# The start of a fused audio-tower block: roots of the lag network written into padded rows, the values' weights split on another engine, and a new order of the first stage

## The chip, the cores and the metric

The kernel runs on the 8 cores of one Trainium2 chip. Each core has a TensorE (matrix products; PE in the profile), a VectorE (DVE), a ScalarE (ACT), a GpSimd (POOL) and a SyncE (SP) that issues transfers; they have their own instruction streams and meet through semaphores. Every core handles 4 of the 32 sequences with a full copy of the weights, and no core talks to another. The time of a run is the device time in microseconds (us) of the slowest core, so a core that is late in one place alone sets it.

## The reference

Input is x of 32 sequences, 375 steps, 128 features. Three parts follow one another:

```python
h = causal_filter(x)                    # per sequence and feature, 128 taps, a decay from sigmoid(x_last @ W + b) -> 248 steps
z = layernorm(h)
u, v = silu(z @ Wu.T + bu), silu(z @ Wv.T + bv)            # 384 channels each
a = rpe_net(lags)                       # 496 lags through the lag network, no dependence on x
h = h + (u * circular_conv(v, a)) @ Wo.T + bo
g = softmax(layernorm(h) @ Wg + bg)     # top 2 of 8 experts, mixed
h = h + sum_e g_e * (relu(layernorm(h) @ W1_e + b1_e) @ W2_e + b2_e)
```

The lag network is `h = idx*Wp + bp`, then three times `h = relu(h / (rms(h) + 1e-8)) @ Wl + bl`, then one last such division with `@ Wr + br`. The kernel does not divide between the layers: it keeps h times its root mean square, so that the bias of a layer is multiplied by the accumulated scale, and divides once at the end.

## The kernel before

The work of a core is one straight program per engine, written out by hand; the order of the lines is the order of execution on that engine, and the `wait_ge` calls are the only thing that ties the engines together. Features lie on the 128 partitions, and a half `t` of the core's sequences (2 sequences, 496 positions) is one tile. Products that must be accurate are made of three: a high part and a low part of both factors (`split_product`). Low parts of weights come from a negated copy to which a transfer adds the original (`accum_op=ALU.add`).

The first 23 us hold, side by side:

- the causal filter: VectorE's `conv_start` and `conv_rest` (scans, lines 1143 to 1153) of halves 0 and 1, and `conv_out` on ScalarE (880, 882) and VectorE (1160, 1162), which gives `ht`;
- the lag network on TensorE: `net_mean` (488) takes the mean square of a half of the lags, ScalarE's `net_rms_row` (864) its root into `n_rms`, VectorE's `net_scale_row` (1131, 1134) builds the accumulated scale `n_scale`, TensorE's `net_layer` (494) and `net_bias` (501) add weights and bias into one bank, and ScalarE's `net_in` (868, 869) makes square and relu for the next layer. The last layer is `net_last` (510), `net_last_bias` (516) and `net_last_scale` (526), which turns the scale into a column; after it come `t_sq`, `t_rms`, `t_g` and `t_fold` on ScalarE and VectorE, and `lag_spectrum` (560) on TensorE;
- the first layer norm: `centred` (533), ScalarE's `norm_in` (888) and `norm_keep` (891), `variance` (539), `norm_rms` (896), VectorE's `norm_rstd` and `norm_spread`, `spread_rstd` (549), `norm_xn` (1195), ScalarE's `norm_hi` (901), VectorE's `norm_lo` (1199);
- the splitting of the weights of u and v (`uv_sb` into `uv_hi` and `uv_lo`, 768 columns, 373 to 376) and of `wr` (380 to 383) by GpSimd.

`keep_busy(n)` (471) issues n products whose result nobody reads. Then `v_chunk` (589 to 592), `spectrum`, `forward` (464 to 466), `u_chunk`, `inverse` and the experts follow. The buffers `w1_raw` (the first expert weights, 2 MB) lie over tiles of the first stage, so SyncE issues their four transfers (302) only after the splits: `sp.wait_ge(uv_lo_done, 16)` and `sp.wait_ge(wr_lo_done, 16)`. ScalarE reads the first of them in `w1_high(0)` (873, 874), which stands ahead of `eo_high(1)` (938), `w1_high(1)` and `v_silu(4)` to `v_silu(7)` (945). `u_chunk(0)` of TensorE waits for the fifth of those (`v_act` at 5), as it writes the bank that `v_silu(4)` reads.

Of the kernel before, what the change touches and what calls it, by code (L numbers as in the profile page):

```python
# [19 lines left out]
NB = 2  # L20
# [26 lines left out]
R_BL, R_BR, R_END = 0, 3 * P, 3 * P + CH  # L47
# [3 lines left out]
def build(nc, x, start, lagw, uv, uv_first, wo, rows, w1, w2, lag_dft, fwd_parts, inv_parts, out):  # L51
    comb_dram = nc.dram_tensor("comb_dram", [T, NE * GROUPS, HALF], F32).ap()

    with ExitStack() as ctx:
# [15 lines left out]
        mean_col = sb("mean_col", [P, 1])  # L70
# [47 lines left out]
        n_rms = in_sbuf(net)("n_rms", [1, LAGS])  # L118
# [4 lines left out]
        n_scale = [fb(f"n_scale{l}", [P, LAGS]) for l in range(2)]  # L123
# [24 lines left out]
        def second_weights(half):  # L148
# [51 lines left out]
        lagw0_in, uv_in, vb_in, bu_in = sem("lagw0_in"), sem("uv_in"), sem("vb_in"), sem("bu_in")  # L200
# [55 lines left out]
        NORM_BANKS = (2, 5)  # L256
        VAR_BANKS = (6, 3)
        UV_BANKS = (6, 7, 4, 5)
        V_BANKS = (4, 6, 7, 4) + UV_BANKS
# [6 lines left out]
        def variance_of(t):  # L266
            return bank[VAR_BANKS[t]][0:HALF, 0:GROUPS]

# [16 lines left out]
        def _(sp):  # L285
            sp.dma_start(start_sb[:], start).then_inc(start_in, 16)
            sp.dma_start(lagw_sb[:, 0:2 * P], lagw[:, 0:2 * P]).then_inc(lagw0_in, 16)
            sp.dma_start(xt[0][:], x[:, 0:NB, :]).then_inc(x_in[0], 16)
            sp.dma_start(uv_sb[16:P], uv[16:P]).then_inc(uv_in, 16)
            sp.dma_start(uv_sb[1:16], uv[1:16]).then_inc(uv_in, 16)  # L290
            sp.dma_start(uv_sb[0:1], uv_first[1:2]).then_inc(uv_in, 16)
            sp.dma_start(lagw_sb[:, 2 * P:M_END], lagw[:, 2 * P:M_END]).then_inc(lagw_in, 16)
            for t in range(1, T):
                sp.dma_start(xt[t][:], x[:, NB * t:NB * t + NB, :]).then_inc(x_in[t], 16)
            sp.dma_start(lag_table[:], lag_dft).then_inc(lag_dft_in, 16)
# [41 lines left out]
        def _(pool):  # L337
            pool.iota(idx_i[:, 0:LO], pattern=[[1, LO]], base=0, channel_multiplier=0).then_inc(iota_done, 1)
            pool.iota(idx_i[:, LO:LAGS], pattern=[[-1, LO]], base=0, channel_multiplier=0).then_inc(iota_done, 1)
            pool.memset(mean_col[:], 1.0 / D).then_inc(consts, 1)  # L340
            pool.memset(centre[:], -1.0 / D).then_inc(consts, 1)
            pool.memset(ident[:], 0.0).then_inc(consts, 1)
            pool.memset(ones[:], 1.0).then_inc(consts, 1)
            pool.memset(half_neg[:], -0.5).then_inc(consts, 1)
            pool.wait_ge(consts, 5)
            pool.affine_select(out=centre[:], in_=centre[:], compare_op=ALU.not_equal, fill=1.0 - 1.0 / D,
                               base=0, pattern=[[-1, P]], channel_multiplier=1).then_inc(picked, 1)
            pool.affine_select(out=ident[:], in_=ident[:], compare_op=ALU.not_equal, fill=1.0,
                               base=0, pattern=[[-1, P]], channel_multiplier=1).then_inc(picked, 1)
            pool.iota(iota_i[:], pattern=[[0, GROUPS], [1, NE]], base=0, channel_multiplier=0).then_inc(iota_done, 1)  # L350
            pool.memset(two_ones[:].bitcast(F32), 0.0).then_inc(padded, 1)
            pool.memset(vb_pad[:].bitcast(F32), 0.0).then_inc(padded, 1)
            pool.wait_ge(padded, 2)
            pool.memset(two_ones[0:1].bitcast(F32), 1.0).then_inc(padded, 1)
            pool.memset(two_ones[LOW_ROW:LOW_ROW + 1].bitcast(F32), 1.0).then_inc(padded, 1)

            pool.wait_ge(start_in, 16)
            pool.wait_ge(padded, 4)
# [16 lines left out]
            pool.dma_start(uv_lo[:], uv_sb[:], accum_op=ALU.add).then_inc(uv_lo_done, 16)
            pool.tensor_copy(uv_hi[:], uv_sb[:]).then_inc(uv_hi_done, 1)
            pool.wait_ge(x_in[1], 16)
            pool.dma_start(fwd_hl[:], fwd_parts).then_inc(fwd_hl_in, 16)
            pool.wait_ge(lagw_in, 16)
            pool.tensor_scalar(wr_lo, lagw_sb[:, M_R:M_R + CH], -1.0, None, ALU.mult).then_inc(wr_neg_done, 1)  # L380
            pool.wait_ge(wr_neg_done, 1)
            pool.tensor_copy(wr_hi, lagw_sb[:, M_R:M_R + CH]).then_inc(wr_hi_done, 1)
            pool.dma_start(wr_lo, lagw_sb[:, M_R:M_R + CH], accum_op=ALU.add).then_inc(wr_lo_done, 16)
# [41 lines left out]
            pool.wait_ge(rows_in, 16)  # L425
# [35 lines left out]
        def _(pe):  # L461
# [22 lines left out]
            MS, HW = (bank[0], bank[4]), (bank[1], bank[5])  # L484

            def net_mean(l, h):
                pe.wait_ge(net_sq, 2 * l + h + 1)
                pe.matmul(MS[h][0:1, 0:LO], mean_col[:], n_sq[:, half_of(h)], start=True, stop=True).then_inc(net_ms, 1)  # L488

            def net_layer(l, h):  # L490
                pe.wait_ge(net_relu, 2 * l + h + 1)
                if l == 0:
                    pe.wait_ge(lagw0_in, 16)
                pe.matmul(HW[h][:, 0:LO], lagw_sb[:, M_L0 + P * l:M_L0 + P * l + P], n_relu[:, half_of(h)],  # L494
                          start=True, stop=False)

            def net_bias(l, h):
                if l == 0:
                    pe.wait_ge(rows_in, 16)
                pe.wait_ge(net_scale, 2 * l + h + 1)  # L500
                pe.matmul(HW[h][:, 0:LO], row_sb[:, R_BL + P * l:R_BL + P * l + P], n_scale[l % 2][:, half_of(h)],
                          start=False, stop=True).then_inc(net_hw, 1)

            def net_last(h):

                pe.wait_ge(net_relu, 5 + h)
                if h == 0:
                    pe.wait_ge(lagw_in, 16)
                for q in (2 * h, 2 * h + 1):
                    pe.matmul(HW[0][0:HALF, P * q:P * q + P], n_relu[:, HALF * q:HALF * q + HALF],  # L510
                              lagw_sb[:, M_L0 + 2 * P:M_L0 + 3 * P], start=q == 0, stop=False, skip_group_check=True)

            def net_last_bias(h):
                pe.wait_ge(net_scale, 5 + h)
                for q in (2 * h, 2 * h + 1):
                    mm = pe.matmul(HW[0][0:HALF, P * q:P * q + P], n_scale[0][:, HALF * q:HALF * q + HALF],
                                   row_sb[:, R_BL + 2 * P:R_BL + 3 * P], start=False, stop=q == LQ - 1,
# [3 lines left out]

            def net_last_scale():

                pe.wait_ge(consts, 4)
                for q in range(LQ):
                    mm = pe.matmul(MS[0][0:HALF, q:q + 1], n_scale[0][0:1, HALF * q:HALF * q + HALF], ones[0:1, 0:1],
                                   start=True, stop=True)
                mm.then_inc(t_scale_mm, 1)
# [7 lines left out]
            def variance(t):  # L536
                pe.wait_ge(sq_done, t + 1)
                for q in range(GROUPS):
                    mm = pe.matmul(variance_of(t)[:, q:q + 1], sq1[t][:, HALF * q:HALF * q + HALF], mean_col[:],
# [3 lines left out]
            def spread_rstd(t):  # L543

                if t == 0:
                    pe.wait_ge(consts, 5)
# [5 lines left out]
            def lag_spectrum(k):  # L552

                if k == 0:
                    pe.wait_ge(lag_dft_in, 16)
# [19 lines left out]
            def v_chunk(k):  # L575
                t, q = k // GROUPS, k % GROUPS
                if k == 0:
                    pe.wait_ge(padded, 4)
                    pe.wait_ge(vb_done, 16)
                    pe.wait_ge(uv_hi_done, 1)  # L580
                    pe.wait_ge(uv_lo_done, 16)
# [12 lines left out]
            def u_chunk(k):  # L594
# [3 lines left out]
                else:  # L598
                    pe.wait_ge(u_act, k - 3)
                split_product(bank[UV_BANKS[k % 4]][:, 0:TOK], uv_hi[:, P * c:P * c + P], uv_lo[:, P * c:P * c + P],  # L600
                              hl1[t][:, 0], hl1[t][:, 1], True, True).then_inc(u_mm, 1)

            def forward(b):

                for m in range(MF):
                    f = slice(HALF * m, HALF * m + HALF)
                    o = bank[m][0:HALF, 0:CH]
                    if b == 0:

                        if m == 0:  # L610
                            pe.wait_ge(fwd_hl_in, 16)
# [46 lines left out]
            def prep_var(t):  # L658
                pe.wait_ge(sq2_done, t + 1)
                pe.wait_ge(xc2_done, t + 1)  # L660
                for q in range(GROUPS):
                    mm = pe.matmul(AT[0:HALF, q:q + 1], sq2[:, HALF * q:HALF * q + HALF], mean_col[:],
# [26 lines left out]
            pe.wait_ge(consts, 1)  # L689
# [9 lines left out]
            keep_busy(2)  # L699
            centred(0)  # L700
            for h in range(2):
                net_bias(1, h)
            variance(0)
            for h in range(2):
                net_mean(2, h)
            for h in range(2):
                net_last(h)
            keep_busy(2)
            spread_rstd(0)
            keep_busy(2)  # L710
# [3 lines left out]
            net_last_scale()  # L714
# [135 lines left out]
        def _(act):  # L850

            act.wait_ge(zeroed, 1)
            act.dma_start(row_sb[0:1], rows).then_inc(rows_in, 16)
            for row in (0, LOW_ROW):
# [698 lines left out]
```

## Time and profile before

| what | value |
|---|---|
| median of 3 runs | 167.98 us (167.58 to 168.61) |
| the profiled execution | 167.61 us; span of its slowest core 165.8 us |
| spans of the eight cores | 165.8, 164.8, 164.8, 164.7, 165.0, 164.8, 164.5, 164.8 us |
| PE busy | 160.1 us, 97% of the span |
| DVE, ACT, POOL busy | 128.0, 127.2, 73.9 us |
| chain that ended last | PE 89%, DVE 4%, POOL 2%, DMA 1%, ACT 1% |

The span runs from the first to the last instruction of one core; the time of the execution is 1.8 us longer than it. PE is busy nearly everywhere, also in the first stage, where products are small. A busy share says that records follow each other without a gap; it does not say that they run at the full clock.

### The profile page before, as it was taken

What the parts mean: (1) busy time and instruction counts of PE and PEld (TensorE: products, weight loads), DVE (VectorE), ACT (ScalarE), POOL (GpSimd) and SP (SyncE); (2) the same over time, 40 slices, a digit from 0 to 9 for tenths busy, and PEclk for the clock granted to TensorE, in tenths of its full rate; (3) what the DMA queues carried; (4) which work ended last, traced back from release to release, by engine and by line L of the source; (5) the groups of instructions that cost most, each with busy time, mean ns of one, the idle gap of its engine ahead of it and who ended that gap; (6) DMA issues with size and microseconds to landing.
All of it is one profiled execution on the core that took longest, in us unless ns stands there. A gap on an engine that the chain in (4) does not pass through costs nothing.

```text
span 165.8 us, 2580 instructions; the slowest of 8 cores (164.5 to 165.8 us)
## 1 busy us (share of the span) xinstructions
PE 160.1 (97%) x814; PEld 132.5 (80%) x814; DVE 128.0 (77%) x261; ACT 127.2 (77%) x232; POOL 73.9 (45%) x71
## 2 busy tenths in 40 slices
PE   7899999999999999899999999999999999999991
PEld 7446798999997898688877878788888888888890
DVE  6887888696999997764794956989886776596763
ACT  3565768999997764868874878697988888899960
POOL 7589502263566872600288275343034321434142
PEclk9999999999999999999999999999999999999999
DMA  5946759999053599743830000000004830000001
GB/s 74 236 162 142 168 105 298 286 250 241 0 93 48 112 236 196 127 83 67 291 138 0 0 2 0 0 0 4 0 4 78 326 149 4 2 0 0 0 0 61
DMA packets 5603, 16.52 MB, mean 100 GB/s; under 512 B 1119, under 2 KB 2017, under 8 KB 5334
## 3 DMA queue, kind: packets, MB, share of 16 engines
q1 hardware_dynamic: 4096, 11.14, 23.7%
q0 software_dynamic: 1488, 5.21, 16.4%
q8 instruction: 6, 0.10, 0.2%
q14 instruction: 7, 0.06, 0.1%
q10 hardware_dynamic: 6, 0.01, 0.0%
HBM read 15.23 MB, written 0.54 MB: 95 GB/s over the span
## 4 chain that ended last, share of the span: by engine, by line
PE 89%; DVE 4%; POOL 2%; DMA 1%; issue 1%; ACT 1%; DVEq 0%
PE ps L795 9%; PE ps L794 9%; PE ps L772 8%; PE ps L776 8%; PE ps L773 8%; PE ps L816 8%; PE ps L651 3%; PE ps L464 3%; PE ps L466 3%; PE ps L465 3%; PE ps L637 3%; PE ps L488 2%; PE ps L638 2%; PE ps L639 2%; PE ps L494 2%; DVE ys L1280 2%
## 5 line engine op out<-in xcount | busy, mean ns | idle before, releaser
L1454 DVE TENSOR_TENSOR hid_lo<-hid,hid_hi 128x496 fp32r<-128x496 f32 x64 | 49.6, 777 | 21.7 <-ACT hid_hi L1062 21.3
L1056 ACT ACTIVATE hid<-ps,start_sb 128x496 f32<-128x496 f32 x64 | 43.1, 674 | 14.8 <-PE ps L776 12.2
L452 POOL TENSOR_TENSOR h<-h,scaled 128x496 f32<-128x496 f32 x15 | 25.1, 1677 | 58.5 <-DVE scaled L1420 58.5
L1062 ACT ACTIVATE hid_hi<-hid 128x496 fp32r<-128x496 f32 x64 | 39.1, 611 | 0.5
L772 PE MATMUL ps<-hl,w_hi 128*128 128x496 f32 x64 | 26.2, 410 | 0.0
L794 PE MATMUL ps<-hid_hi,w_hi 128*128 128x496 f32 (+1 forms) x68 | 25.5, 375 | 0.0
L795 PE MATMUL ps<-hid_hi,w_lo 128*128 128x496 f32 (+1 forms) x68 | 25.4, 374 | 0.0
L776 PE MATMUL ps<-hl,w_hi 128*128 128x496 f32 x64 | 24.9, 390 | 0.0
L773 PE MATMUL ps<-hl,w_lo 128*128 128x496 f32 x64 | 24.7, 387 | 0.0
L816 PE MATMUL ps<-hid_lo,w_hi 128*128 128x496 f32 x60 | 23.2, 386 | 0.0
L637 PE MATMUL ps<-inv_hl,y_hi 124*128 124x248 f32 x48 | 14.5, 302 | 0.6 <-POOL y_lo L418 0.6
L794 PEld LDWEIGHTS ps<-hid_hi,w_hi 128*128 128x128 f32 x68 | 12.8, 188 | 2.3
L795 PEld LDWEIGHTS ps<-hid_hi,w_lo 128*128 128x128 f32 x68 | 12.8, 188 | 2.3
L772 PEld LDWEIGHTS ps<-hl,w_hi 128*128 128x128 f32 x64 | 12.0, 188 | 2.8 <-issue 0.5
L776 PEld LDWEIGHTS ps<-hl,w_hi 128*128 128x128 f32 x64 | 12.0, 188 | 2.7 <-DVE hl L1330 0.4
L773 PEld LDWEIGHTS ps<-hl,w_lo 128*128 128x128 f32 x64 | 12.1, 188 | 2.6 <-issue 0.7
L638 PE MATMUL ps<-inv_hl,y_hi 124*128 124x248 f32 x48 | 13.3, 278 | 0.0
L639 PE MATMUL ps<-inv_hl,y_lo 124*128 124x248 f32 x48 | 13.3, 277 | 0.0
L816 PEld LDWEIGHTS ps<-hid_lo,w_hi 128*128 128x128 f32 x60 | 11.3, 188 | 2.2
L1420 DVE SCALAR_TENSOR_TENSOR scaled<-ps,start_sb,cb 128x496 f32<-128x496 f32 x15 | 10.9, 728 | 1.2 <-DMA cb<-comb_dram 1.2
L637 PEld LDWEIGHTS ps<-inv_hl,y_hi 124*128 124x128 f32 x48 | 9.0, 188 | 1.9 <-POOL y_lo L418 1.3
L418 POOL TENSOR_TENSOR y_lo<-ys,y_hi 124x768 fp32r<-124x768 f32 x4 | 7.6, 1912 | 5.4 <-ACT y_hi L989 4.3
(207 smaller groups left out, 326.9 us busy)
## 6 DMA issues: line engine op xcount, KB each, us to landing
cb<-comb_dram SPq DMA_DIRECT2D x8, 496.0 KB, 7.7
w_lo<-w POOLq DMA_DIRECT2D x6, 512.0 KB, 6.8
w_raw<-w SPq DMA_DIRECT2D x4, 512.0 KB, 7.7
w_raw<-w SPq DMA_DIRECT2D x2, 1024.0 KB, 7.7
inv_hl<-inv_parts POOLq DMA_DIRECT2D x1, 868.0 KB, 9.6
xt<-x_t SPq DMA_DIRECT2D x2, 375.0 KB, 6.6
lag_table<-lag_dft SPq DMA_DIRECT2D x1, 480.5 KB
fwd_hl<-fwd_parts POOLq DMA_DIRECT2D x1, 480.5 KB, 4.9
```

The source lines that it names most:

```text
L452: pool.tensor_tensor(h2[t][:], h2[t][:], scaled[e % 2][:], ALU.add).then_inc(added, 1)
L637: pe.matmul(o, yh, hi, start=m == 0, stop=False, skip_group_check=True)
L638: pe.matmul(o, yh, lo, start=False, stop=False, skip_group_check=True)
L772: pe.matmul(o, w1_hi[:, e, w], hl3[t][:, 0], start=True, stop=False)
L773: pe.matmul(o, w1_lo[:, e, w], hl3[t][:, 0], start=False, stop=False)
L776: pe.matmul(o, w1_hi[:, e, w], hl3[t][:, 1], start=False, stop=True).then_inc(up_mm, 1)
L794: pe.matmul(o, w_hi, a, start=f == 0, stop=False)
L795: pe.matmul(o, w_lo, a, start=False, stop=False)
L816: pe.matmul(DOWN[e % 2][:, 0:TOK], w_hi, hid_lo[k % NR][:], start=False, stop=f == FC - 1).then_inc(down_mm, 1)
L1056: act.activation(hid[j % NH][:], bank[k % 2][:, 0:TOK], ACT.Relu, bias=col(C_B1 + k)).then_inc(hid_r, 1)
L1062: act.activation(hid_hi[j % NR][:], hid[j % NH][:], ACT.Copy).then_inc(hid_h, 1)
L1454: dve.tensor_tensor(hid_lo[k % NR][:], hid[j % NH][:], hid_hi[k % NR][:].bitcast(F32), ALU.subtract).then_inc(hid_l, 1)
```

## The change

1. **Roots straight into rows.** `mean_pad` has 64 zero columns ahead of the column of 1/128, so that `net_mean` of layer l leaves its result on partition 64, 32 or 0 (`RMS_ROWS`), and ScalarE writes the root into that row of one tile `net_rows`; row 96 is ones. The bias rows in `row_sb` stand four times, at rows 64, 32, 0 and 96, scaled by powers of 1e-8 by GpSimd. VectorE's `net_scale_row` is gone, `net_last_scale` too: the last bias product has a 129th column that gives the scale.
2. **TensorE's order.** `net_bias(1, h)` stands directly behind layer 1, ahead of `centred(0)`; `net_mean(2, h)` ahead of `variance(0)`; `net_last` and `net_last_bias` directly behind `variance(0)`, then `centred(1)`; of three `keep_busy(2)` in this stretch one is left, ahead of `spread_rstd(0)`.
3. **Loads.** The values' half of `uv_sb` (384 columns) is loaded alone and early, u's half after the table of the lags; smaller first piece of `lagw`; the bias rows are issued by SyncE.
4. **Splits.** The values' half is negated and copied by ScalarE (`uv_lo`, `uv_hi`), and so is the values' bias. u's half stays with GpSimd, but behind `wait_ge(lo_done, 1)`. The first transfer of `w1_raw` now waits for `u_lo_done` as well.
5. **Small things.** VectorE runs both `conv_rest(1, b)` before `norm_rstd(0)`; `t_sq` is reduced before `norm_lo(0)`; `t_g` is made in two pieces; other banks.

```diff
         def _(sp):
             sp.dma_start(start_sb[:], start).then_inc(start_in, 16)
-            sp.dma_start(lagw_sb[:, 0:2 * P], lagw[:, 0:2 * P]).then_inc(lagw0_in, 16)
+            sp.dma_start(lagw_sb[:, 0:P], lagw[:, 0:P]).then_inc(lagw0_in, 16)
+            sp.wait_ge(zeroed, 1)
...
+            load_part(slice(CH, 2 * CH), v_in)
...
+            load_part(slice(0, CH), u_in)
...
-            sp.wait_ge(uv_lo_done, 16)
+            sp.wait_ge(v_lo_done, 16)
             sp.wait_ge(wr_lo_done, 16)
+            sp.wait_ge(u_lo_done, 16)
             for h in range(4):
                 sp.dma_start(w1_raw[:, 2 * h:2 * h + 2], w1[:, 2 * h:2 * h + 2]).then_inc(w1_in[h], 16)
...
+            pool.wait_ge(rows_in, 16)
+            for l in range(3):
+                layer = slice(R_BL + P * l, R_BL + P * l + P + l // 2)
+                pool.tensor_scalar(row_sb[:, layer], row_sb[:, layer], eps_rows[:, l:l + 1], None, ALU.mult
+                                   ).then_inc(rows_scaled, 1)
...
+            pool.wait_ge(u_in, 48)
+            pool.wait_ge(lo_done, 1)
+            pool.tensor_scalar(uv_lo[:, 0:CH], uv_sb[:, 0:CH], -1.0, None, ALU.mult).then_inc(u_neg_done, 1)
+            pool.wait_ge(u_neg_done, 1)
+            add_low(uv_lo[:, 0:CH], uv_sb[:, 0:CH], u_lo_done)
+            pool.tensor_copy(uv_hi[:, 0:CH], uv_sb[:, 0:CH]).then_inc(u_hi_done, 1)
...
             def net_bias(l, h):
-                if l == 0:
-                    pe.wait_ge(rows_in, 16)
-                pe.wait_ge(net_scale, 2 * l + h + 1)
-                pe.matmul(HW[h][:, 0:LO], row_sb[:, R_BL + P * l:R_BL + P * l + P], n_scale[l % 2][:, half_of(h)],
+                pe.wait_ge(rows_scaled, l + 1)
+                pe.wait_ge(net_rms, 2 * l + h + 1)
+                pe.matmul(HW[h][:, 0:LO], row_sb[:, R_BL + P * l:R_BL + P * l + P], net_rows[:, half_of(h)],
                           start=False, stop=True).then_inc(net_hw, 1)
...
-            def net_last_scale():
...
             net_rms_row(1, 0)
+            act.wait_ge(v_in, 48)
+            act.activation(uv_lo[:, CH:2 * CH], uv_sb[:, CH:2 * CH], ACT.Copy, scale=-1.0).then_inc(v_neg_done, 1)
             conv_out(0, 0)
             net_rms_row(1, 1)
-            norm_in(0)
             net_in(2, 0)
             net_in(2, 1)
-            norm_rms(0)
+            norm_in(0)
             for h in range(2):
                 net_rms_row(2, h)
+            norm_rms(0)
+            act.activation(uv_hi[:, CH:2 * CH], uv_sb[:, CH:2 * CH], ACT.Copy).then_inc(v_hi_done, 1)
             norm_keep(0)
             conv_out(1, 0)
             conv_out(1, 1)
-            norm_hi(0)
             act.wait_ge(net_hw, 5)
...
             norm_in(1)
+            norm_hi(0)
...
-            for h in range(2):
-                net_scale_row(0, h)
             conv_start(0)
...
-            for h in range(2):
-                net_scale_row(1, h)
             conv_start(1)
-            conv_rest(1, 0)
+            for b in range(NB):
+                conv_rest(1, b)
             norm_rstd(0)
             norm_spread(0)
-            conv_rest(1, 1)
-            for h in range(2):
-                net_scale_row(2, h)
             norm_xn(0)
-            norm_lo(0)
 
             dve.wait_ge(t_sq_done, 1)
             dve.tensor_reduce(t_ss[:], t_sq[:], AX.X, ALU.add).then_inc(t_steps, 1)
-            dve.wait_ge(t_scale_mm, 1)
+            norm_lo(0)
             dve.wait_ge(t_rms_done, 1)
...
```

How it moves TensorE's instructions between the second layer's bias and the first `v_chunk`; before (`n_scale` is the accumulated scale, `sc` the squares of the layer norm, `busy` the filler):

```order
L471 MATMUL ps<-busy 128x128 x2
L533 MATMUL ps<-ht,centre 128x496
L501 MATMUL ps<-n_scale,row_sb 128x248 x2
L539 MATMUL ps<-mean_col,sc 124x1 x4
L488 MATMUL ps<-n_sq,mean_col 1x248 x2
L510 MATMUL ps<-lagw_sb,n_relu 124x128 x4
L471 MATMUL ps<-busy 128x128 x2
L549 MATMUL ps<-spread,half_neg 128x496
L471 MATMUL ps<-busy 128x128 x2
L516 MATMUL ps<-row_sb,n_scale 124x128 x4
L533 MATMUL ps<-ht,centre 128x496
L526 MATMUL ps<-ones,n_scale 124x1 x4
```

and of the change:

```order
L543 MATMUL ps<-net_rows,row_sb 128x248 x2
L570 MATMUL ps<-ht,centre 128x496
L530 MATMUL ps<-n_sq,mean_pad 1x248 x2
L576 MATMUL ps<-mean_pad,sc 124x1 x4
L553 MATMUL ps<-lagw_sb,n_relu 124x128 x4
L561 MATMUL ps<-row_sb,net_rows 124x129 x4
L570 MATMUL ps<-ht,centre 128x496
L512 MATMUL ps<-busy 128x128 x2
L586 MATMUL ps<-spread,half_neg 128x496
```

Two fillers and the four single-column products are gone, and the second `centred` (L570) stands ahead of `spread_rstd` (L586) instead of behind it.

GpSimd from the values' bias to the transfers of `inv_hl`; of the change (`uv_lo` and `uv_hi` at 384 columns are first the values' half, added to by transfer alone, then u's half):

```order
L400 DMA vb_pad<-vb_sb 1x16x24
L400 DMA uv_lo<-uv_sb 128x384
L407 TENSOR_SCALAR wr_lo<-lagw_sb 128x384
L400 DMA wr_lo<-lagw_sb 128x384
L410 CAST wr_hi<-lagw_sb 128x384
L413 DMA fwd_hl<-fwd_parts 112x992
L413 DMA fwd_hl<-fwd_parts 12x992
L416 TENSOR_SCALAR uv_lo<-uv_sb 128x384
L400 DMA uv_lo<-uv_sb 128x384
L419 CAST uv_hi<-uv_sb 128x384
L465 DMA inv_hl<-inv_parts 112x1984
```

Before, both halves of u and v were split in one piece ahead of `fwd_hl`; now u's half stands behind it, and behind the wait for `norm_lo(0)`.

## Rows read from the trace of the kernel before

**Rows 1.** First line of the page, and the clock that was granted in 40 slices.

```profile
span 165.8 us, 2580 instructions; the slowest of 8 cores (164.5 to 165.8 us)
PEclk9999999999999999999999999999999999999999
```

**Rows 2.** TensorE's timeline, core 0, then core 1: start, us, engine, line, operation.

```profile
8.17 1.86 PE L501 MATMUL ps<-n_scale,row_sb 128*128 128x248 f32 x4
...
7.09 1.00 PE L501 MATMUL ps<-n_scale,row_sb 128*128 128x248 f32 x4
```

**Rows 3.** The chain that ended last, core 0: start us, us, what.

```profile
12.50 0.44 PE ps L471 x4
12.95 0.83 PE ps L533 x2
13.78 0.84 PE ps L501 x4
14.62 0.86 PE ps L539 x8
15.48 0.93 PE ps L488 x4
16.41 1.07 PE ps L510 x8
...
17.92 0.86 PE ps L549 x2
...
19.23 0.87 PE ps L516 x8
...
20.93 0.95 PE ps L526 x8
...
22.84 0.28 PE ps L589
```

**Rows 4.** ScalarE's timeline, core 0.

```profile
15.52 0.26 ACT L896 ACTIVATE rs_r<-ps,eps_col 124x4 f32<-124x4 f32 x1
...
18.53 0.40 ACT L880 ACTIVATE ht<-sc,coef 128x124 f32<-128x124 f32 x1 [0.68 <-DVE sc L1153]
18.84 0.38 ACT L882 ACTIVATE ht<-sc,coef 128x124 f32<-128x124 f32 x1
...
31.00 0.65 ACT L873 ACTIVATE w_hi<-w_raw 128x512 fp32r<-128x512 f32 x1
...
33.84 1.32 ACT L945 ACTIVATE V<-ps 124x384 f32<-124x384 f32 x3
```

**Rows 5.** VectorE's timeline, core 0.

```profile
19.05 0.66 DVE L1195 TENSOR_TENSOR xt<-ps,xc 128x496 f32<-128x496 f32 x1
20.39 0.68 DVE L1199 TENSOR_TENSOR hl<-xt,hl 128x496 fp32r<-128x496 f32 x1 [0.68 <-ACT hl L901]
...
23.14 0.76 DVE L1233 TENSOR_TENSOR t_fold<-t_g 124x256 f32<-124x256 f32 x2
```

**Rows 6.** GpSimd's timeline, core 0, then one row of core 2.

```profile
15.95 1.21 POOL L380 TENSOR_SCALAR wr_lo<-lagw_sb 128x384 fp32r<-128x384 f32 x1
...
26.33 1.13 POOL L424 DMA_DIRECT2D inv_hl<-inv_parts  x2 [7.48 <-PE ps L560]
...
7.20 3.90 POOL L367 TENSOR_SCALAR vb_pad<-vb_sb 1x384 fp32r<-1x384 f32 x1
```

**Rows 7.** SyncE's timeline, core 0; then wr_lo's transfer, core 0, from issue to landing.

```profile
21.06 2.11 SPq L302 DMA_DIRECT2D w_raw<-w  x4
...
DMA to landing us min/median/max: 3.1/3.1/3.1
```

**Rows 8.** The four w1_raw transfers, issue to landing: core 3, then core 4.

```profile
DMA to landing us min/median/max: 3.9/5.2/8.5
...
DMA to landing us min/median/max: 6.7/9.9/14.3
```

**Rows 9.** TensorE's timeline, core 0, first product of u_chunk(0).

```profile
35.10 0.38 PE L464 MATMUL ps<-hl,uv_hi 128*128 128x496 f32 x1
```

More of the change, by code:

```diff
@@ L122, in build @@
         fb("net_rest", [P, 2 * LAGS])
-        n_scale = [fb(f"n_scale{l}", [P, LAGS]) for l in range(2)]
+        net_rows = fb("net_rows", [P, LAGS])
+        eps_rows = fb("eps_rows", [P, 3])
         t_ss, t_rms, t_scale = (fb(n, [HALF, LQ]) for n in ("t_ss", "t_rms", "t_scale"))
@@ new lines, in _ @@
+            pool.wait_ge(net_eps, 2)
+            for l in range(3):
+                for row in NET_ROWS:
+                    power = (row - RMS_ROWS[l]) // 32
+                    if power > 0:
+                        pool.memset(eps_rows[row:row + 32, l:l + 1], 1e-8 ** power).then_inc(net_eps, 1)
+            pool.wait_ge(net_eps, 8)
+            pool.wait_ge(zeroed, 2)
+            pool.memset(net_rows[ONE_ROW:ONE_ROW + 1], 1.0).then_inc(zeroed, 1)
+            pool.memset(two_ones[0:1].bitcast(F32), 1.0).then_inc(padded, 1)
@@ new lines, in _ @@
+            pool.memset(two_ones[LOW_ROW:LOW_ROW + 1].bitcast(F32), 1.0).then_inc(padded, 1)
+            pool.wait_ge(zeroed, 3)
+            pool.wait_ge(padded, 4)
+            pool.wait_ge(rows_in, 16)
+            for l in range(3):
+                layer = slice(R_BL + P * l, R_BL + P * l + P + l // 2)
+                pool.tensor_scalar(row_sb[:, layer], row_sb[:, layer], eps_rows[:, l:l + 1], None, ALU.mult
+                                   ).then_inc(rows_scaled, 1)
+            pool.affine_select(out=ident[:], in_=ident[:], compare_op=ALU.not_equal, fill=1.0,
+                               base=0, pattern=[[-1, P]], channel_multiplier=1).then_inc(picked, 1)
@@ L520, in net_last_bias @@
                     mm.then_inc(net_hw, 1)
-            def net_last_scale():
[L524 to L528, printed above, removed]
             def centred(t):
@@ L698, in _ @@
                 net_layer(1, h)
-            keep_busy(2)
+            for h in range(2):
+                net_bias(1, h)
             centred(0)
             for h in range(2):
-                net_bias(1, h)
+                net_mean(2, h)
             variance(0)
             for h in range(2):
-                net_mean(2, h)
-            for h in range(2):
                 net_last(h)
-            keep_busy(2)
-            spread_rstd(0)
-            keep_busy(2)
             for h in range(2):
@@ L713, in _ @@
             centred(1)
-            net_last_scale()
+            keep_busy(2, 4)
+            spread_rstd(0)
             variance(1)
@@ L850, in _ @@
         def _(act):
-            act.wait_ge(zeroed, 1)
-            act.dma_start(row_sb[0:1], rows).then_inc(rows_in, 16)
-            for row in (0, LOW_ROW):
-                act.dma_start(vb_sb[row:row + 1], uv[0:1, CH:2 * CH]).then_inc(vb_in, 16)
+            two = bass.AP(uv.tensor, uv.offset + CH, [[0, 2], [1, CH]])
+            act.dma_start(vb_sb[0:LOW_ROW + 1:LOW_ROW], two).then_inc(vb_in, 16)
             act.preload_act_table_set("sigmoid_and_others")
@@ L1087, in _ @@
             dve.memset(eps_col[:], LN_EPS).then_inc(eps_done, 1)
-            dve.memset(row_sb[:, R_BL:R_BR], 0.0).then_inc(zeroed, 1)
-            for l in range(2):
-                dve.memset(n_scale[l][:], 0.0).then_inc(zeroed, 1)
+            dve.memset(row_sb[:, R_BL:R_BL + 3 * P], 0.0).then_inc(zeroed, 1)
+            dve.memset(net_rows[:], 0.0).then_inc(zeroed, 1)
             dve.wait_ge(iota_done, 2)
```

190 lines of the change are left out of this document (101 added, 89 removed).

## The prediction

> **What bounds the kernel now.** I read the spans of the cores first, then the chain that ended last, then each engine's timeline of the first 40 us, on all eight cores. The slowest core has 165.8 us, the fastest 164.5 [rows 1]: core 0 alone is about 1 us behind, and it sets the time. Its second place is not in the work but in the pace: the four records of the first layer's two bias products take 1.86 us on core 0 and 1.00 on core 1, and begin 1.1 us later [rows 2]. Core 0's records run at half the pace of core 1's, as at 1.2 against 2.4 GHz, though the granted clock reads 9 tenths or more in every slice [rows 1]; below 10 us I therefore go by the durations. From 12.5 us on, core 0 has the same durations as the others, and its chain is TensorE without a gap, product after product, up to `v_chunk(0)` at 22.84 [rows 3]. There the reader is to see two kinds of pieces: those that somebody waits for, and those that nobody does (the fillers, 0.44 each, three of them, and the single-column products of `net_last_scale`, 0.95).
>
> From 22.84 on PE stays without a gap for over 30 us, so what the stage gives up early is kept to the end only if no wait opens behind it.
>
> **The change part by part, on core 0.**
>
> *What leaves TensorE.* Two fillers (2 x 0.44) and `net_last_scale` (0.95) [rows 3]: 1.83 us. If the path were TensorE alone, that would be the gain.
>
> *What the new order makes of it.* Layer 1 ends at 12.50 as before, since up to there core 0 waits for its own slow products and not for VectorE's scale; that the six `net_scale_row` are gone costs and brings nothing on this core. Then bias 0.84, `centred(0)` 0.83, means 0.93, variance 0.86 [rows 3]: the variance ends at 12.50 + 3.46 = 15.96 (15.48 before, as the means and the bias now stand ahead of it). `net_last` 1.07 and `net_last_bias` 0.87 end at 17.90. Next in TensorE's order is `centred(1)`, and it waits for ScalarE. ScalarE's order behind the variance is: the root, 0.04 and 0.26 [rows 4]; the new copy `uv_hi` of 384 columns, 0.42 (a third of the 1.32 for three results of that size [rows 4]); `norm_keep(0)`, some 0.5; and the four halves of `conv_out(1, *)`, which follow each other in 0.31 [rows 4], 1.24. They end 2.46 after the variance, at 18.4, and with 0.1 for the semaphore `centred(1)` starts at 18.5. TensorE has stood idle for 0.6. `centred(1)` 0.83, the filler 0.44, `spread_rstd(0)` 0.86: 20.65. Before, this product ended at 17.92 + 0.86 = 18.78 [rows 3].
>
> *Behind it.* `norm_xn`, `norm_hi`, `norm_lo` took from 19.05 to 21.07 [rows 5], 2.02, and do so again: `norm_lo(0)` ends at 22.7 (21.07 before). `variance(1)` covers 0.86 of this; then TensorE is idle for 1.2, and `v_chunk(0)`, which waits for `norm_lo(0)`, starts at 22.8. Before: 22.84. **The 1.83 us are all given back to waits.** The fold began 2.07 after `norm_lo(0)` [rows 5]; about 0.6 of that was the sum over squares, which now stands ahead, so it begins at 24.2 and `lag_spectrum(0)` starts near 24.6, 0.1 to 0.3 later than two `v_chunk`s of 0.7 each would let it. On the other cores, which reach layer 1 earlier, the same walk leaves a gain of about 0.8, but their spans have no say as long as core 0 is last.
>
> *GpSimd's contention.* In the filter, work of GpSimd and of VectorE stretched each other (a negation of one row took 3.90 on core 2 [rows 6]). It goes from there, worth up to 0.6 on cores that waited for `ht`; core 0 did not. It comes back after `norm_lo(0)`, where u's half is negated beside the folds. The Trainium skill ("SBUF — State Buffer", SBUF: two separate sides) says that the port pair of the two is an exclusive lock held for a whole instruction. By that a fold that meets the negation would wait for up to all of it, and the sum of this step would be +1.2 at most instead of +0.3. The 3.90 us agree with a lock rather than a share.
>
> *The early rows.* The bias rows must be loaded, and scaled by GpSimd in three operations of 128 columns (a third of 1.21 each [rows 6]), before 8.17 [rows 2]. GpSimd's other work up to there are fills of 0.1 to 0.4. I cost this at nothing; its cover is about 1.5 us on core 0, and less on the fast cores.
>
> *The expert weights.* This is the term that decides. SyncE issued the first transfer of `w1_raw` at 21.06 [rows 7]. Now it waits for `u_lo_done`, and u's low half isn't begun before `norm_lo(0)`: 22.7, 0.1, the negation 1.21 as for the 384 columns of `wr` [rows 6], 0.3 until its transfer is issued, and 3.1 to its landing as for `wr` [rows 7]. That makes 27.4. The first of the four transfers landed between 3.9 and 6.7 after its issue [rows 8]; I take the middle, 5.3, since the ends are the fastest and the slowest of eight cores: 32.7. ScalarE reads it at 31.00, and `v_silu(4)` follows 2.84 later [rows 4], 0.5 long: 34.3. `u_chunk(0)` starts at 35.10 [rows 9] and waits for that `v_silu`, so 0.76 us are to spare. ScalarE is 32.7 - 31.0 = 1.7 late, of which 0.94 reaches TensorE; the 0.1 to 0.3 from the folds lie inside it. Queued behind the waiting `w1_high(0)` are `eo_high(1)`, for `forward(1)`, and all `v_silu`s; the first has over 4 us to spare, so `u_chunk(0)` is the one that pays. With the ends 3.9 and 6.7 the same sum gives nothing beyond the 0.3, and 2.3.
>
> The transfers of `inv_hl` were issued at 26.33 [rows 6], 5.3 after `w1_raw`; now they go out just ahead of it. The Trainium skill ("DMA: Bandwidth & Descriptors", Queues, rings and completion order) says that each engine takes turns between the queues with work, packet by packet. By that 512 KB would need the time of 1,024; at the 280 to 370 GB/s of that stretch this is an estimate of 2.8 to 3.7 us of moving beside the start, near 5.3 and no end of my range. No row shows the two in this order.
>
> *Later on.* `w2_raw` now stands in SyncE's queue behind a later `w1_raw`, and `inv_hl` shares its time. Both had landed some 4 us or more before their first reader ran; that cover hides a delay of 2 to 3 us, and I cost them at nothing. Were it gone, `inverse(0)` and the second weights of the experts would wait for the rest.
>
> **The sum.** 0 from the first stage, +0.94 from the weights: 167.61 + 0.94 = 168.55 for an execution like the profiled one. That one lies 0.37 under the median of 167.98, so I say 168.9.
>
> **The rivals.**
>
> *A gain of the full 1.83.* The waits that I see on ScalarE would have to be hidden: if the slowest core of a run were one of those that warm early, and the weights came in time, what leaves TensorE would be gained. For it: cores 1 to 7 have 0.8 or more to gain by the same walk, and the filter's stretching is gone there. Against it: three of three runs lie at or above the profiled time, so a late core is the rule. 167.98 - 1.83 = 166.15. Chance 0.17.
>
> *Nothing happens.* The weights land within 4.6 us of issue on the slow core (31.0 + 0.76 - 27.4 = 4.4, and 0.2 for the folds). Core 3 had 3.9 [rows 8], with no other transfer near. The first stage then leaves 0 to 0.3: 168.1. Chance 0.22.
>
> *Slower through GpSimd.* The negation of u's half meets VectorE's folds and takes 3.90 [rows 6] instead of 1.21: 2.7 more on the path to `u_lo_done`, 0.94 + 2.7 = 3.6, 171.6. It decides once the negation takes over 2 us, since then even a middling landing costs over 1%. For it: three cores had such a stretch beside the filter. Against it: VectorE's work at this place is short pieces with waits between. Chance 0.14.
>
> *Slower through the clock.* TensorE is idle for 0.6 and 1.2 us ahead of `v_chunk(0)` and for 0.9 ahead of `u_chunk(0)`, where it had no gap. If its pace fell to the half, as in the first row of [rows 2] against the second (1.86 for 1.00), some 2 us more: 171. Gaps of 0.8 near 7 us on two cores did not do it. Chance 0.05.
>
> **How the numbers follow.** The forecast, weights late by 1 to 3 us, has 0.42; its own range is 168.3 to 170.3. What a measurement here can tell from no change is about 1%, 1.7 us. Faster by over 1% (under 166.3): most of the first rival, 0.15. Slower by over 1% (over 169.7): the last two rivals, 0.19, and the upper part of the forecast, 0.12, so 0.31. The rest, 0.54, is no change. The range for 8 in 10 goes from 166.2 to 171.0: it leaves out half of the GpSimd rival and a part of the first.
>
> **What would show it.** In the profile after: idle of ScalarE ahead of `w1_high(0)`, ended by a transfer, and idle of PE ahead of `u_chunk(0)`, ended by ScalarE's V; the first `w1_raw` issued at 25 to 28 us; idle of PE ahead of the second `centred`, ended by `ht`, and ahead of `v_chunk(0)`, ended by `hl`; `v_chunk(0)` of the slowest core at 22.8. The prediction is wrong if `w1_raw` is issued before 25 us on the slowest core, if it lands within 4 us although `inv_hl` moves, or if `v_chunk(0)` starts under 22 us there. A late bias row would show as idle of PE ahead of the first `net_rows` product.

## The result and the profile after

173.62 us median of 4 runs (171.66 to 174.25) against 167.92 (167.58 to 168.61) for the kernel before: ratio 1.031, 95% interval 1.025 to 1.036, slower. The ratio leaves out the execution of 174.25, which lies over 1.5% above the fastest of 171.66, though both dies (cores 0 to 3 and 4 to 7) have the same median span of 165.9 in it. I had forecast 168.9, with a range to 171.0 and 0.31 for slower.

The spans of the cores of the profiled execution (174.25 us), and the granted clock of each over its whole span:

```profile
core 0: 170.5 us, clock 0.990
core 1: 165.9 us, clock 0.988
...
core 4: 172.4 us, clock 0.975
```

The three shown stand for all: cores 2, 3, 5, 6 and 7 are at 165.8 to 166.0 like core 1. So 4.7 and 7.4 us are lost on two cores, and the other six are still 1.0 to 1.5 over what they had (164.5 to 164.8). Which cores are late changes from run to run: one in the execution of 171.66, three in each of the other two. Here is the profile's line of the chain that ended last on core 4, in shares of the span; before, PE had 89% and DMA 1%:

```profile
PE 78%; DMA 7%; ACT 5%; DVE 4%; POOL 2%; issue 2%; DVEq 0%; ACTq 0%; SPq 0%; POOLq 0%
```

The timelines of core 0, late, one engine after the other (start, duration, engine, line, tiles, count, idle time ahead and what ended it):

```profile
25.51 1.11 POOL L465 DMA_DIRECT2D inv_hl<-inv_parts  x2
26.14 2.48 SPq L323 DMA_DIRECT2D w_raw<-w  x4
34.98 0.63 ACT L911 ACTIVATE w_hi<-w_raw 128x512 fp32r<-128x512 f32 x1 [5.00 <-DMA w_raw<-w]
21.47 0.41 PE L626 MATMUL ps<-vb_pad,two_ones 128*124 128x384 f32 x1 [1.45 <-DVE hl L1231]
23.00 1.91 PE L597 MATMUL ps<-lag_table,t_fold 124*128 124x248 f32 x8
38.33 0.78 PE L505 MATMUL ps<-hl,uv_hi 128*128 128x496 f32 x1 [4.19 <-ACT V L991]
```

And of core 1, one of the six:

```profile
26.39 1.11 POOL L465 DMA_DIRECT2D inv_hl<-inv_parts  x2 [1.15 <-PE ps L597]
25.86 1.76 SPq L323 DMA_DIRECT2D w_raw<-w  x4
31.04 0.64 ACT L911 ACTIVATE w_hi<-w_raw 128x512 fp32r<-128x512 f32 x1
21.15 0.41 PE L626 MATMUL ps<-vb_pad,two_ones 128*124 128x384 f32 x1 [1.45 <-DVE hl L1231]
23.22 2.87 PE L597 MATMUL ps<-lag_table,t_fold 124*128 124x248 f32 x8
35.16 0.38 PE L505 MATMUL ps<-hl,uv_hi 128*128 128x496 f32 x1
```

Core 0 issues `inv_hl` 0.6 us ahead of `w_raw`, and ScalarE stands idle for 5.00 us until `w_raw` has landed; `u_chunk(0)` (L505) follows 4.19 late. Core 1 issues them the other way round and waits for nothing. GpSimd issues `inv_hl` when the lag spectrum (L597) is done and its own small pieces before it are through, which is at 25.5 on core 0. On core 1 the lag spectrum takes 2.87 instead of 1.91 us, and the windows say why (busy time of each engine, then granted clock, share of the DMA engines, GB/s). Core 1, then core 0:

```profile
22.00:24.00 2.00, 2.00 (x7) 1.88 (x6) 1.83 (x8) 1.40 (x3) 1.69 (x4) 0.50 0.04 8
```

```profile
22.00:24.00 2.00, 2.00 (x12) 1.73 (x11) 1.86 (x8) 1.62 (x4) 1.69 (x3) 1.00 0.04 12
34.00:38.00 4.00, 0.14 (x1) 0.00 (x0) 2.06 (x3) 3.02 (x6) 1.06 (x1) 0.98 1.04 363
38.00:42.00 4.00, 3.67 (x11) 3.03 (x11) 1.03 (x2) 2.87 (x7) 1.64 (x2) 0.59 1.07 278
```

In each row the third value from the end is the granted clock. Core 1 runs at 0.50, that is 1.2 GHz, behind the idle time of 1.45; core 0 stays at 2.4 GHz there, and pays: its lag spectrum is ready early, `inv_hl` overtakes `w_raw`, and behind the stall its clock falls too (0.59 at 38 to 42 us). **The cores whose clock held are the late ones.** The DMA share of 0.04 shows the hole that the change leaves: before, `w_raw` was already moving there (0.83 on core 0 at 22 to 24).

### The profile page after: what moved, and what is told of

Read it like the earlier page. It is cut to its first block, busy times and chain, and to the rows that moved or that the text cites. A ratio compares the mean times of both kernels' runs of the same rounds, so it can differ in the third digit from the quotient of the medians.

```text
span 172.4 us, 2566 instructions; the slowest of 8 cores (165.8 to 172.4 us)
## 1 busy us (share of the span) xinstructions
PE 160.0 (93%) x798; PEld 132.4 (77%) x798; DVE 126.1 (73%) x255; ACT 129.3 (75%) x236; POOL 74.4 (43%) x84
## 4 chain that ended last, share of the span: by engine, by line
PE 78%; DMA 7%; ACT 5%; DVE 4%; POOL 2%; issue 2%; DVEq 0%; ACTq 0%; SPq 0%; POOLq 0%
PE ps L832 8%; PE ps L831 8%; PE ps L809 8%; PE ps L813 8%; PE ps L810 8%; PE ps L853 8%; DMA w_raw<-w 6%; PE ps L691 3%; PE ps L505 3%; PE ps L677 3%; PE ps L506 2%; PE ps L507 2%; PE ps L678 2%; PE ps L679 2%; PE ps L530 2%; PE ps L512 2%
## 5 line engine op out<-in xcount | busy, mean ns | idle before, releaser
L1481 DVE TENSOR_TENSOR hid_lo<-hid,hid_hi 128x496 fp32r<-128x496 f32 x64 | 48.3, 757 | 23.9 <-ACT hid_hi L1108 23.5
L493 POOL TENSOR_TENSOR h<-h,scaled 128x496 f32<-128x496 f32 x15 | 25.5, 1698 | 58.2 <-DVE scaled L1447 58.2
L831 PE MATMUL ps<-hid_hi,w_hi 128*128 128x496 f32 (+1 forms) x68 | 25.5, 375 | 0.0
L813 PE MATMUL ps<-hl,w_hi 128*128 128x496 f32 x64 | 24.9, 390 | 0.0
```

Source lines behind the costliest of these rows:

```text
L493: pool.tensor_tensor(h2[t][:], h2[t][:], scaled[e % 2][:], ALU.add).then_inc(added, 1)
L813: pe.matmul(o, w1_hi[:, e, w], hl3[t][:, 1], start=False, stop=True).then_inc(up_mm, 1)
L831: pe.matmul(o, w_hi, a, start=f == 0, stop=False)
L1481: dve.tensor_tensor(hid_lo[k % NR][:], hid[j % NH][:], hid_hi[k % NR][:].bitcast(F32), ALU.subtract).then_inc(hid_l, 1)
```

## The experiments

Theory A: the order of `inv_hl` and `w_raw` decides. Theory B: the late issue alone, at 26 us instead of 21, whatever else is in flight. Theory C: the granted clock makes the late cores late, not a transfer. Theory D came after the first four runs: 3 MB are issued together, and whichever comes second is too late. Ratios are to the kernel before, measured alongside.

**The order turned round, and the clock held.** `e1_inv_behind` moves GpSimd's transfers:

```diff
-            pool.wait_ge(g_mm, 2)
-            for rows_of in (slice(0, EVEN_ROWS), slice(EVEN_ROWS, HALF)):
-                pool.dma_start(inv_hl[rows_of], inv_parts[rows_of]).then_inc(inv_in, 16)
             pool.wait_ge(br_in, 16)
             pool.wait_ge(spec_done, 1)
             pool.tensor_tensor(spec[0:1, 0], spec[0:1, 0], row_sb[0:1, R_BR:R_BR + CH], ALU.add).then_inc(spec_bias, 1)
+            pool.wait_ge(g_mm, 2)
+            for rows_of in (slice(0, EVEN_ROWS), slice(EVEN_ROWS, HALF)):
+                pool.dma_start(inv_hl[rows_of], inv_parts[rows_of]).then_inc(inv_in, 16)
```

> The changed kernel, with GpSimd's two transfers of inv_hl issued behind its addition to spec (28.3 to 29.5 us in the trace) and so behind the first expert weights' transfers (26.1 us) on every core. Theory A (the order of the two decides: a core that issues inv_hl at 25.5 us, ahead of w_raw at 26.1, waits 5 to 6 us on ScalarE; a core that issues it at 26.4, behind 25.9, waits nothing): no core waits before w1_high(0); every core's span is 164.5 to 166.0 us as on the undelayed cores of the changed kernel, time 167.0 to 168.2. Theory B (the late issue itself, 26 us instead of 21, makes the transfers land 9 to 10 us later whatever is in flight): the waits of 5 to 6 us stay, 172 to 174. Theory C (TensorE's granted clock, not a transfer, makes the late cores late): unchanged, 172 to 174. A further risk under A: inv_hl, needed by about 41 us and landing 11 us after its issue in the trace, arrives at 40 to 41 and costs up to 1 us.

`e2_fillers` changes TensorE's program, and `e3_both` has both edits:

```diff
             variance(1)
+            keep_busy(6, 4)
             v_chunk(0)
```

> The changed kernel with six products on the zero tile between variance(1) and v_chunk(0), where TensorE sat idle 1.45 us: the granted clock of six cores was 0.50 at 22 to 24 us, and of the two late cores 1.00. Theory A: the clock stays at 1.00 on all cores, so that the lag spectrum ends by 25.1 us everywhere, inv_hl is issued at 25.2 to 25.5 ahead of w_raw on all eight, and all eight cores wait 5 to 6 us: spans of 170 to 172 on every core, time 172.5 to 174.5, so that a better clock makes the kernel no faster or slower. Theory C (the clock is what costs): all spans about 164.7, time 166.8 to 167.2. Theory B gives 172 to 174 too, but with the same wait on cores of either order.

> Both of the two edits before: the six products ahead of v_chunk(0), and inv_hl behind the addition to spec. Theory A: no core waits for w_raw and no core's clock falls at 22 us: spans 164.3 to 164.8 on all cores, time 166.4 to 167.0, under the 167.9 of the kernel before. Theory B: 171 to 174, since the weights are still issued at 26 us. Theory C: the same 166.8 to 167.2 as the products alone.

| run | time | ratio, 95% interval | spans of the cores |
|---|---|---|---|
| e1_inv_behind | 172.87 | 1.030 (1.023 to 1.037) | 166.3 to 170.8 |
| e2_fillers | 174.16 | 1.035 (1.028 to 1.042) | 167.8 to 172.8 |
| e3_both | 171.13 | 1.020 (1.013 to 1.027) | 166.1 to 169.6 |

e2 did what A says, against C: the clock at 22 to 24 us is 1.00 on all eight cores, and now TensorE waits 3.2 to 5.3 us ahead of `u_chunk(0)` on all eight (ScalarE 4.0 to 6.2, where I had expected 5 to 6). Core 1 of it, and its first `w_hi`:

```profile
25.65 1.11 POOL L465 DMA_DIRECT2D inv_hl<-inv_parts  x2
26.32 3.30 SPq L323 DMA_DIRECT2D w_raw<-w  x4
35.84 0.63 ACT L912 ACTIVATE w_hi<-w_raw 128x512 fp32r<-128x512 f32 x1 [5.71 <-DMA w_raw<-w]
39.19 0.78 PE L505 MATMUL ps<-hl,uv_hi 128*128 128x496 f32 x1 [4.89 <-ACT V L992]
```

Its core 0 waited 3.18 with the clock at 1.00 behind it and has 167.8 us; core 2 waited 4.72 and ran at 0.59 at 38 to 42 us, and has 171.2. The wait differs by 1.5 and the span by 3.4. Core 2 had also begun `v_chunk(0)` 0.2 later, which leaves 1.7 for the fall behind the stall; this is the difference of two cores, and no run isolates it.

e1 and e3 missed what A gave, 167.0 to 168.2 and 166.4 to 167.0. ScalarE's wait for `w_raw` shrank to 0 to 1.6 us in e1 and 0 to 2.5 in e3, so B is a part of it (an issue at 26 leaves no slack) and not the 5 us; but `inv_hl`, now issued at 28.8 to 30.4, became the late one. Core 4 of e1:

```profile
30.32 1.12 POOL L468 DMA_DIRECT2D inv_hl<-inv_parts  x2
25.82 1.78 SPq L323 DMA_DIRECT2D w_raw<-w  x4
31.04 0.64 ACT L911 ACTIVATE w_hi<-w_raw 128x512 fp32r<-128x512 f32 x1
44.57 0.38 PE L677 MATMUL ps<-inv_hl,y_hi 124*128 124x248 f32 x1 [3.14 <-DMA inv_hl<-inv_parts]
```

I had allowed that risk 1 us; it was 0.4 to 3.3. So moving `inv_hl` by 3 us cured one wait and made another, and e1 is no clean test of the order. Theory D was made from this; e8 and e9 below test the order by itself.

**The reader moved instead.** `e4_act_late` leaves transfers alone:

```diff
-            w1_high(0)
             eo_high(1)
-            w1_high(1)
             v_silu(4)
             ...
             v_silu(7)
+            w1_high(0)
+            w1_high(1)
```

> The changed kernel with ScalarE's two splits of expert weights (w1_high(0) and w1_high(1), 2.5 us together) behind the last v_silu instead of ahead of v_silu(4). Theory A and theory B: the weights still land 9 to 10 us late (35.0 to 35.9 us), but nothing of the values' half waits for that any more: v_silu(4) runs at about 31 us and u_chunk(0) starts by 34.2 to 35.2; ScalarE reaches the split at 34 to 35 and waits up to 1 us there, time 167.5 to 169. Rival: the 2.5 us of splitting, and any wait for the weights, now stand ahead of the silus of u, which TensorE's first inverse products wait for (41.3 us): up to 2.5 us on every core, 169.5 to 171.5. Theory C: unchanged, 172 to 174.

169.39, 1.010 (1.007 to 1.014), just over the 167.5 to 169 expected: of the 3% two thirds are back, though the weights land at 33.6 to 35.1 on five cores. So the way from the landing to TensorE is the one read from the rows. ScalarE's splitting now makes `u_chunk` wait 0.6 to 1.2 for a bank (`ACT u`), and three cores' clock fell early: 167.6, the others 165.8 to 166.7.

**Weights early again.** `e5_w1_early` takes one wait out of SyncE's program; `e6_early_fill` adds e2's six products:

```diff
             sp.wait_ge(wr_lo_done, 16)
-            sp.wait_ge(u_lo_done, 16)
             for h in range(4):
```

> The changed kernel without SyncE's wait for the addition to u's low half (u_lo_done) ahead of the first expert weights: w_raw is issued at about 17.8 us, when wr_lo has landed, instead of 26.1, into the stretch of 20 to 24 us in which the core's transfers were at a share of 0.02 to 0.05. What the first four runs left is theory D (3 MB, w_raw and inv_hl, are issued within 1 us of 26; whichever is second lands 9 to 15 us later and is waited for, w_raw by v_silu(4), inv_hl by the first inverse product). D: both waits go, cores stand at 165.9 us where the clock falls at 22 us and at about 164.5 where it doesn't, time 167.2 to 168.1, as before the change. Theory A, the order alone: here w_raw is ahead too, but inv_hl was late in the run with it ahead; if the transfers were slow in themselves, 2 us of the wait for inv_hl would stay, 169 to 171. Theory C (clock): 172 to 174.

> The same with the six products on the zero tile ahead of v_chunk(0). D: no wait for w_raw nor inv_hl, no fall of the clock at 22 us: spans of 164.2 to 164.8 us on all cores, time 166.4 to 167.0; 0.7 to 1.3 us below the run without the products, which is what the fall of the clock costs. If the clock costs nothing of its own, the same as without them.

e5: 167.97, 1.001 (0.997 to 1.006). `w_raw` goes out at 15.9 to 17.5 us, and no core waits for it or for `inv_hl`. This one line is the whole 3%. The cores fall in two groups, by the clock at 22 to 24 us: where it holds 164.4 to 164.7, where it falls 165.9, 165.9 and 167.3. The cores of e5:

```profile
core 0: 164.4 us, clock 0.995
...
core 2: 165.9 us, clock 0.986
...
core 5: 167.3 us, clock 0.986
core 6: 165.9 us, clock 0.988
```

e6: **166.45, 0.990 (0.987 to 0.994), 1.0% under the kernel before and well under the changed one.** All cores of the profiled execution are at 164.4 to 164.8, and the executions lie within 166.36 to 166.90. Against e5 the six products, which add nothing to the result, are worth 1.5 us.

**The loss brought into the kernel before.** `e8_before_late` and `e9_before_behind` add one wait to it, and differ by one event:

```diff
             sp.wait_ge(wr_lo_done, 16)
+            sp.wait_ge(g_mm, 2)      # e8;  e9: sp.wait_ge(g_done, 2)
```

> The kernel before, with one wait added: SyncE issues the first expert weights only when the lag spectrum is done (25.3 us, the same moment at which GpSimd issues inv_hl), instead of at 21.1. Nothing else of the change is in it. Theory D: the change's loss comes back in it: a wait of 2 to 6 us for w_raw or inv_hl on each core, spans 168 to 171, time 170 to 173. Rival, that the loss needs another part of the change: 167.6 to 168.5.

> The kernel before with the first expert weights issued only when ScalarE has copied out the whole lag spectrum (g_done), about 0.5 to 0.9 us behind GpSimd's inv_hl. In the run where both were issued at one moment, w_raw 0.2 us ahead, it landed 3.8 to 5.9 us after its issue and was waited for 0 to 1.0 us, time 168.6. Theory A (which of the two is issued first): here w_raw lands 8 to 10 us after its issue, at 34 to 36 us, v_silu(4) and u_chunk(0) wait 2.5 to 4.5 us as on the late cores of the changed kernel, spans 168 to 171.5 on all cores, time 171 to 173. Rival (only the moment counts): 0.5 us more than the 168.6, 168.8 to 169.3.

e8: 168.56, 1.006 (1.001 to 1.011), less than the 170 to 173 that theory D gave; SyncE turned out to be 0.2 us ahead of GpSimd. e9: four of its five executions took 173.76 to 174.45 (the fifth 187.98), against 168.95 for the kernel before measured alongside, some 3% more; there is no interval for it. Core 0 of e8, then of e9:

```profile
25.22 2.03 SPq L303 DMA_DIRECT2D w_raw<-w  x4
25.42 1.13 POOL L425 DMA_DIRECT2D inv_hl<-inv_parts  x2 [4.51 <-PE ps L561]
31.18 0.63 ACT L874 ACTIVATE w_hi<-w_raw 128x512 fp32r<-128x512 f32 x1 [0.97 <-DMA w_raw<-w]
```

```profile
24.90 1.98 SPq L303 DMA_DIRECT2D w_raw<-w  x4
24.70 1.13 POOL L425 DMA_DIRECT2D inv_hl<-inv_parts  x2 [6.90 <-PE ps L561]
33.07 0.63 ACT L874 ACTIVATE w_hi<-w_raw 128x512 fp32r<-128x512 f32 x1 [3.58 <-DMA w_raw<-w]
```

With `w_raw` 0.2 us ahead it first landed 3.8 to 6.1 us after its issue, with it 0.2 behind 6.5 to 8.8, on all eight cores of each. That is theory A's order, in a kernel without the rest of the change, at issue times that overlap (24.8 to 26.2 and 24.9 to 25.8). e9's spans are 165.8 to 172.0, where I had expected 168 to 171.5.

This also corrects theory D. In e8, as on the six good cores of the changed kernel, `inv_hl` was issued second, 0.2 to 0.6 us behind, and nobody waited for it: it landed by 39.0 at the latest, and its first reader ran at 39.9 to 41.5. Second place was too late for `w_raw` in the changed kernel, in e2 and in e9, and for `inv_hl` only when it was issued at 28.8 us or later.

**Beyond it.** `e11_u_early` is e2 without `pool.wait_ge(lo_done, 1)`, the other way to bring `w_raw` forward. `e7_spread_first` and `e10_spread_fitted` are e6 with `spread_rstd(0)` ahead of `centred(1)`:

```diff
-            centred(1)
             keep_busy(2, 4)
             spread_rstd(0)
+            centred(1)
+            keep_busy(3, 4)         # e10 only
             variance(1)
             keep_busy(6, 4)         # e10: 1
```

> The same again, with the two older zero-tile products and spread_rstd(0) moved ahead of centred(1). In the changed kernel spread_rstd(0) starts at 17.93 us while its input is ready at 17.15 (VectorE's spread, 16.55 and 0.6); started at 17.2 it brings xn, its high and low parts and v_chunk(0) 0.7 us forward, from 21.15 to 20.45. Expected: spans 163.6 to 164.2, time 165.7 to 166.4. Rival: the lag spectrum, whose scales wait for VectorE and ScalarE behind centred(1)'s square, becomes what TensorE waits for behind v_chunk(1), and the time stays as without the move, 166.4 to 167.0.

> The run with spread_rstd(0) ahead of centred(1) again, with the zero-tile products fitted to the idle time it left: three ahead of variance(1), where TensorE sat idle 0.67 us, and one, not six, ahead of v_chunk(0), whose input was ready at 19.97 us while the six products ran to 21.04. Expected: v_chunk(0) at 20.1, and, if nothing else is late, 0.9 us less than with the six: spans 163.3 to 163.7, time 165.3 to 165.9. Rival: ScalarE, which at 20.2 to 22.0 us loads a table (1.28 us) and keeps xc1, is next; g_hi and g_lo are then no earlier than before (23.1 to 24.8), TensorE waits for them in the spectrum, and the time stays 166.2 to 166.8.

> The changed kernel with the six products ahead of v_chunk(0), SyncE's wait for u_lo_done kept, and GpSimd's wait for norm_lo(0) (lo_done) ahead of u's negation taken out: u is split at 16.5 to 18.5 us instead of 21.2 to 24, its addition lands at about 22, and w_raw is issued at about 22 instead of 26.1, ahead of inv_hl by 3 us. Theory D: w_raw lands before ScalarE's 29.6, time as with the weights issued at 17, 166.3 to 167.0. Rival: GpSimd's negation and copy at 16.5 to 19 us stretch beside VectorE's work (1.18 us becomes up to 3.9) and VectorE's xn and low part come later: v_chunk(0) 0.3 to 1.5 us later, 167 to 168.2.

e7: 166.78, 0.994 (0.990 to 0.998), no better than e6; the rival came in (166.4 to 167.0) but for another reason. My six products took what the move had gained: `norm_lo(0)` ended at 19.97 us and they ran to 21.04. e10: 167.83, 0.992 (0.989 to 0.996), where the kernel before took 168.95. I had expected 165.3 to 165.9. In this measurement the granted clock was 0.81 to 0.83 at 38 to 42 us on all cores of e10 and of e11, where e6 had 1.00, so their times can't be set beside e6's. Its first `w_hi` starts at 28.69 on core 0 where e6's starts at 29.55, so the move works in place; at the end it stands 0.3 us under e11, measured alongside (168.15, 0.996, 0.994 to 0.998), and whether it beats e6 stays open. e11 issued `w_raw` at 20.3 to 22.5 and waited for nothing: theory D's cure in another form.

## Why the prediction was wrong

**The step that failed is the landing of `w1_raw`.** I took 5.3 us from issue to landing, from rows in which `w_raw` was issued ahead of `inv_hl` on every core, with 6.7 as the far end. Measured: 8.8 on core 0 and 9.8 on core 4, because `inv_hl` went first; 3.7 on core 1, where it went second. ScalarE's wait was 5.0 us instead of 1.7, and TensorE's 4.19 and 5.18 instead of 0.94. The place, the chain and the readers were as written: `w_raw` at 26.1 (I said 27.4), idle of ScalarE, then of PE ahead of `u_chunk(0)`. I had even written that `inv_hl` now goes just ahead, and left it out of the range because no row showed that order. Its own size would have been a better bound: 961 KB of `inv_hl` at the 280 to 370 GB/s that I had used are 2.7 to 3.5 us on top of 5.3, 8.0 to 8.8.

What the two queues did can be read from the packets. `inv_hl` is on GpSimd's queue (q0), `w_raw` on SyncE's (q1); a row gives packets, MB and share of the DMA engines. Core 0 at 26 to 30 us, then at 30 to 33:

```profile
q0 software_dynamic: 94, 0.75, 78.9%
```

```profile
q1 hardware_dynamic: 100, 0.41, 69.9%
q0 software_dynamic: 55, 0.24, 33.1%
```

Core 1 at 26 to 30, then at 31 to 35:

```profile
q1 hardware_dynamic: 215, 0.82, 77.7%
```

```profile
q0 software_dynamic: 94, 0.73, 68.0%
q1 hardware_dynamic: 94, 0.34, 36.9%
```

On core 0 `w_raw`, issued at 26.14, moved nothing until 30, when three quarters of `inv_hl` were through; on core 1 the places are changed, and `inv_hl` moved nothing until 30. The Trainium skill's turns by packet ("DMA: Bandwidth & Descriptors", Queues, rings and completion order) gave, by my estimate of equal bytes for both queues, 512 KB before the 961 KB were through. The trace agrees with turns by packet once both queues move (94 packets each on core 1), but not with my equal bytes: the packets of `inv_hl` are some 8 KB, those of `w_raw` some 4 KB, so `inv_hl` gets 0.73 MB and `w_raw` 0.34. And it doesn't agree with turns from the start, as one queue had the first 4 us to itself. On core 0 the large piece of `inv_hl` (868 KB) landed 33.1 us into the span, and `w_raw` after it at 34.9. Why the second queue starts so late, no run shows. In e9 it is otherwise: on core 0 `w_raw` moved first, although issued 0.2 us behind (0.26 MB by 27 us), and then got 0.33 MB to the 0.83 of `inv_hl` from 27 to 31, and was late all the same. So the 4 us are not the whole account of the order.

**The clock.** I gave a fall behind idle time 0.05, and it came in two places: early on six of eight cores (behind 1.45 idle, where I had computed 1.2), and behind the stall on core 4 and core 0. It was a second price on the same mechanism, not a rival to it: 1.5 us of span in e5 between cores 0 and 2, some 1.7 in e2.

**The slow core.** I rested the whole forecast on core 0's slow pace below 12.5 us. No core of the profile after has it: the first layer's bias products take 1.00 on core 0, not 1.86 [rows 2], and those of the second begin at 10.52. So `v_chunk(0)` started at 21.47, not 22.8, 1.4 earlier than before [rows 3], and under the 22 us that I had named as a sign of being wrong; on core 1, a fast core, the gain is 0.5 (21.66 before, 21.15 now). `w_raw` was issued 1.3 earlier for the same reason, and as ScalarE was free 1.0 earlier too, the wait hardly changed by it. The walk from there held: `centred(1)` waited 0.53 for `ht` (0.6 computed), `v_chunk(0)` 1.45 for `hl` (1.2). "The 1.83 us are all given back" was too dark: with the weights early and the clock held, e6 has 164.4 to 164.8 where the kernel before had 164.5 to 165.8.

**GpSimd's negation** took 1.18 us, not 3.90. It ran at 21.18 to 22.36 on core 1, across `t_g` and the start of the fold, and neither was stretched: the two folds took 0.76, as before [rows 5]. The exclusive lock that I cited from the Trainium skill ("SBUF — State Buffer", SBUF: two separate sides) did not show at this place. The early rows cost nothing, as said.

## What to carry to other kernels

When a change puts a large transfer behind a new event, list every other transfer that becomes due at that moment, and price the second one with the bytes ahead of it, not by how it landed alone. Then ask which of the two is read first. When two issues on different queues stand within a microsecond, their order can differ from core to core, and a core that is faster elsewhere may get the worse one. Fill idle time of TensorE ahead of a dense stretch only once the work behind it is in order: the same six products made the changed kernel no faster (1.035), and the mended one 1.5 us faster.

## What the runs showed that I had not expected

- Behind an idle time of 1.45 us ahead of `v_chunk(0)`, the same on every core, the granted clock fell to between 0.50 and 0.67 at 22 to 24 us on 15 of 32 cores (6 of 8 in the changed kernel, 3 of 8 each in e1, e4, e5), and on none of the 40 of the five kernels with the six products in that gap (e2, e3, e6, e7, e11). Why only on some cores stays open.
- In the changed kernel the transfer that was issued 0.5 to 0.6 us behind another queue's moved nothing for some 4 us (cores 0 and 1). Once both moved, on core 1 they took turns by packet, and the one with the larger packets got twice the bytes.
- 0.4 us in the relative issue of two transfers, from 0.2 ahead to 0.2 behind, moved the first landing of `w_raw` by some 2.7 us (3.8 to 6.1 against 6.5 to 8.8).
- In the changed kernel the fall of the clock protected a core: it delayed `inv_hl` past `w_raw` and spared TensorE a wait of 4 to 5 us, at a price of 1.5.
